# A Mamba-2 mixer on one core: state copies, one skip product, weight subtractions and output weights change their places

### What does this kernel compute?

```python
proj = jnp.einsum('bsd,ed->bse', x, in_proj_w)
gate, hBC, dt = ...                         # 8192, 8192 + 2*8*128, 128 columns
hBC = silu(conv4(hBC) + conv_b)             # causal, 4 taps
hs, Bm, Cm = ...
xch = hs * dt                               # chunks of 128
Y_diag = einsum('bzlhn,bzshn,bhzls,bzshp->bzlhp', Cc, Bc, L, xch)
states = einsum('bzlhn,bhzl,bzlhp->bzhpn', Bc, decay_states, xch)
Y_off  = einsum('bzlhn,bzhpn,bhzl->bzlhp', Cc, prev, exp(A_cum))
Y = Y_diag + Y_off + hs * D                 # hs * D is the skip product
g = Y * silu(gate)
out = g * rsqrt(mean over the group of g*g + EPS) * norm_w
return einsum('bsi,oi->bso', out, out_proj_w)
```

### Which lines change?

Four moves, with the arithmetic as it was. (1) In chunk 0, VectorE copies the new state out of PSUM before the additions of that chunk, and not after them. (2) The skip product of the last tile runs on VectorE, ahead of these copies, and not on GpSimd. (3) In chunks 1 to 3 GpSimd's first `low_part` waits until the square tree of the chunk before has ended on VectorE. (4) The first four output weight tiles of a later group are handled at steps 4, 6, 8 and 9, and not at 6, 7, 8 and 9.

```diff
--- before.py
+++ after.py
@@ -94,6 +94,7 @@
     return pe.matmul(out, ll, rh, start=False, stop=stop)
 
 
+OUT_STEPS = (4, 6, 8, 9)
 OUT_FIRST = 4
 
 
@@ -781,8 +782,8 @@
                     act.wait_ge(hs_turned, hs_s * q + 1)
                     act.activation(Btok[:, :, :], duo[1][:, :].rearrange("p (c n) -> p c n", n=P),
                                    ACT.Copy).then_inc(b_moved, 1)
-                if q and q % B == 0 and 6 <= n < CT:
-                    out_high(q // B, n - 6)
+                if q and q % B == 0 and n in OUT_STEPS:
+                    out_high(q // B, OUT_STEPS.index(n))
                 if q == Q - 1:
                     for t in {7: (0, 1)}.get(n, ()):
                         n1.norm(act, t)
@@ -919,7 +920,6 @@
             pool.wait_ge(small_in[q % 2], 64 * (q // 2) + 64)
             decayed(q, 0)
             skip_of(q, GT - 2)
-            skip_of(q, GT - 1)
             for c in range(BT_):
                 if 0 < c < last_chunk:
                     pool.wait_ge(off_mm, OFFS * q + c)
@@ -927,6 +927,7 @@
                     pool.tensor_tensor(per(state[:, :]), per(state[:, :]), factor(q, EAL, c),
                                        ALU.mult).then_inc(st_dec, 1)
                 if c:
+                    pool.wait_ge(tree, 3 * (BT_ * q + c))
                     low_part(gate_item(q + 1, 2 * c + 2))
                 low_part(gate_item(q + 1, 2 * c + 3))
                 if c:
@@ -1017,6 +1018,13 @@
             dve.wait_ge(wo_high, GT * g + t + 1 - OUT_FIRST)
             dve.scalar_tensor_tensor(out=wol[:, t, :], in0=wraw[:, t % 2, :], scalar=normw[:, t:t + 1],
                                      in1=plain(woh[:, t, :]), op0=ALU.mult, op1=ALU.subtract).then_inc(wo_low, 1)
+
+        def skip_last(q):
+
+            dve.wait_ge(skip_in[q // B % 2], 32 * (q // B // 2) + 32)
+            dve.wait_ge(hs_turned, hs_s * q + CT - 1)
+            dve.tensor_scalar(uT[:, GT - 1, :], uT[:, GT - 1, :], skip[:, q // B % 2, 2 * GT - 2:2 * GT - 1], None,
+                              ALU.mult)
 
         def rest(q, c):
 
@@ -1159,8 +1167,8 @@
                         n1_moments(3)
                         n1.variance(dve, 1)
                         n1.sum_offset(dve, 0)
-                if q and q % B == 0 and n >= 6:
-                    out_low(q // B, n - 6)
+                if q and q % B == 0 and n in OUT_STEPS:
+                    out_low(q // B, OUT_STEPS.index(n))
             mask(q, 0)
             mixed(q, 0)
             values(q, GT - 2)
@@ -1193,24 +1201,26 @@
                     dve.wait_ge(off_scaled, OFFS * q + c)
                     dve.tensor_tensor(uT[:, :, cs], uT[:, :, cs], ea[:, :, :], ALU.add).then_inc(base_s, 1)
                     dve.wait_ge(base_s, OFFS * q + c)
+                if c == 0:
+                    skip_last(q)
+                    dve.wait_ge(st_mm, OFFS * q + 1)
+                    if q:
+                        dve.wait_ge(off_mm, OFFS * q)
+                    for i in range(2):
+                        last = dve.tensor_copy(half(state, i), state_bank[i][:, :])
+                    last.then_inc(st_new, 1)
+                    dve.wait_ge(skipped, (GT - 1) * (q + 1))
+                    dve.wait_ge(st_new, OFFS * q + 1)
                 dve.wait_ge(diag_mm, n + 1)
-                if c == 0:
-                    dve.wait_ge(skipped, GT * (q + 1))
                 for i in range(2):
                     last = dve.tensor_tensor(uT[:, 4 * i:4 * i + 4, cs], tiles(duo[i][:, :]),
                                              uT[:, 4 * i:4 * i + 4, cs], ALU.add)
                 last.then_inc(y_s, 1)
-                if c < last_chunk:
+                if 0 < c < last_chunk:
                     dve.wait_ge(st_mm, OFFS * q + c + 1)
-                    if c:
-                        dve.wait_ge(st_dec, (OFFS - 1) * q + c)
+                    dve.wait_ge(st_dec, (OFFS - 1) * q + c)
                     for i in range(2):
-                        if c:
-                            last = dve.tensor_tensor(half(state, i), half(state, i), state_bank[i][:, :], ALU.add)
-                        else:
-                            if q:
-                                dve.wait_ge(off_mm, OFFS * q)
-                            last = dve.tensor_copy(half(state, i), state_bank[i][:, :])
+                        last = dve.tensor_tensor(half(state, i), half(state, i), state_bank[i][:, :], ALU.add)
                     last.then_inc(st_new, 1)
                 dve.wait_ge(y_s, n + 1)
                 dve.wait_ge(gate_silu, GT * (q + 1))
```

### Where does the old version spend its time?

How to read it: one execution, slowest core, us unless ns; L and a number is a source line. 1 busy time by engine, 2 the same in 40 slices (tenths; PEclk the granted TensorE clock), 3 DMA queues, 4 the chain that set the end, 5 groups by cost and what they waited for, 6 DMA issues and landing times.

```text
span 2675.9 us, 37640 instructions
## 1 busy us (share of the span) xinstructions
PE 2536.7 (95%) x13167; PEld 2028.1 (76%) x13167; DVE 2012.0 (75%) x2888; ACT 1704.0 (64%) x3515; POOL 1213.8 (45%) x843
## 2 busy tenths in 40 slices
PE   6999999999999999999999997899989999999996
PEld 5787777777787777777777776688778888888874
DVE  4777877877877878778778779754477787778777
ACT  5767667667667667667667666899344555545553
POOL 2645645645646646536536644100443344334422
PEclk9999999999999999999999998999999999999998
DMA  5434334334334334333333432443101110001000
GB/s 172 122 97 137 115 100 138 100 112 133 99 120 128 104 116 123 113 113 114 125 109 117 126 116 99 122 118 95 50 24 40 40 40 33 18 30 40 16 1 32
DMA packets 168905, 244.04 MB, mean 91 GB/s; under 512 B 47632, under 2 KB 115344, under 8 KB 158352
## 3 DMA queue, kind: packets, MB, share of 16 engines
q1 hardware_dynamic: 168720, 241.65, 28.7%
HBM read 236.36 MB, written 5.24 MB: 90 GB/s over the span
## 4 chain that ended last, share of the span: by engine, by line
PE 74%; DVE 14%; POOL 5%; issue 4%; ACT 2%; DMA 0%; SPq 0%; DVEq 0%; POOLq 0%; ACTq 0%
PE mb L92 12%; PE mb L94 11%; PE mb L93 11%; PE bank L92 7%; PE bank L94 7%; PE bank L93 7%; PE pair L1991 3%; PE mb L589 3%; PE mb L601 3%; PE mb L611 2%; DVE tmp L954 2%; POOL uT L874 2%; DVE hs L982 2%; PE mb L469 1%; DVE sgT L994 1%
## 5 line engine op out<-in xcount | busy, mean ns | idle before, releaser
L852 POOL TENSOR_TENSOR in_wl<-ring,in_wh 128x512 fp32r<-128x512 f32 x288 | 419.6, 1458 | 585.5 <-ACT in_wh L643 585.1
L92 PE MATMUL mb<-xh,in_wh 128*128 128x512 f32 x1152 | 478.8, 416 | 3.3 <-POOL in_wl L852 1.6
L954 DVE SCALAR_TENSOR_TENSOR tmp<-mb,cw,tmp 128x511 f32<-128x511 f32 (+2 forms) x480 | 357.3, 747 | 138.1 <-ACT tmp L767 126.1
L94 PE MATMUL mb<-xh,in_wl 128*128 128x512 f32 x1152 | 456.1, 396 | 0.0
L93 PE MATMUL mb<-xl,in_wh 128*128 128x512 f32 x1152 | 455.7, 396 | 0.0
L653 ACT ACTIVATE mix<-mix,msmall 128x128 f32<-128x128 f32 x1024 | 306.2, 389 | 44.5 <-DMA mix<-row_decays 44.3
L767 ACT ACTIVATE tmp<-mb,cw 128x512 f32<-128x512 f32 x160 | 124.6, 779 | 273.8 <-PE mb L94 273.8
L1803 POOL TENSOR_TENSOR qk<-ra,rb 128x512 f32<-128x512 f32 x80 | 103.0, 1287 | 377.2 <-DVE rb L2092 377.2
L92 PEld LDWEIGHTS mb<-xh,in_wh 128*128 128x128 f32 x1152 | 217.7, 189 | 57.2 <-issue 14.5
L94 PEld LDWEIGHTS mb<-xh,in_wl 128*128 128x128 f32 x1152 | 216.9, 188 | 51.9
L93 PEld LDWEIGHTS mb<-xl,in_wh 128*128 128x128 f32 x1152 | 217.6, 189 | 46.8 <-issue 4.1
(11 more groups left out here) (287 smaller groups left out, 6087.7 us busy)
## 6 DMA issues: line engine op xcount, KB each, us to landing
ring<-in_w_in SPq DMA_DIRECT2D x288, 256.0 KB, 4.0
mix<-row_decays SPq DMA_DIRECT2D x64, 1024.0 KB, 5.6
tmp<-exp_rows SPq DMA_DIRECT2D x96, 256.0 KB, 3.9
wraw<-in_w_out SPq DMA_DIRECT2D x64, 256.0 KB, 4.7
wqkv<-in_w_qkv SPq DMA_DIRECT2D x8, 1536.0 KB, 6.5
q<-in_codes SPq DMA_DIRECT2D x14, 768.0 KB, 6.4
am<-in_scales SPq DMA_DIRECT2D x28, 384.0 KB, 5.1
wo<-in_w_o SPq DMA_DIRECT2D x8, 1024.0 KB, 4.8
```

What stands on the lines that cost most here:

```text
L92: pe.matmul(out, lh, rh, start=start, stop=False)
L94: return pe.matmul(out, ll, rh, start=False, stop=stop)
L852: pool.tensor_tensor(wl[:, it % 2, :], ring[:, it % RING, :], plain(wh[:, it % 2, :]), ALU.subtract).then_inc(w_low, 1)
L954: ins = dve.scalar_tensor_tensor(out=tmp[:, n % TMP, a:], in0=step_bank[n % 4][:, 0:512 - a], scalar=cw[:, n, TAPS - 1 - a:TAPS - a], in1= ...
```

### How long did it take before?

| | |
|---|---|
| measured, median of 3 | 2674.93 us |
| profiled execution, its own time | 2677.65 us |
| span of its profile | 2675.9 us |
| TensorE clock granted, share of full | 0.989 |
| TensorE (PE) busy | 2536.7 us, 95% |
| VectorE (DVE) busy | 2012.0 us, 75% |
| ScalarE (ACT) busy | 1704.0 us, 64% |
| GpSimd (POOL) busy | 1213.8 us, 45% |
| chain that ended last | PE 74%, DVE 14%, POOL 5%, issue 4%, ACT 2% |

### Faster or slower?

The kernel needs nearly the same time, 0.22% less.

The changed kernel took 2669.87 us (median of 8 runs, 2662.66 to 2672.72) against 2675.24 us before (8 runs, 2670.59 to 2680.65). The ratio is 0.9978, 95% interval 0.9969 to 0.9988: faster by 0.2%, 5 to 6 us, where 23 us were forecast. The range of the forecast (2638 to 2666) does not hold it.

What follows compares the result with a forecast made beforehand. The prediction took TensorE, busy 95% of the span, to bound the kernel, so only its idle time could be given back: 17 + 8 + 3 - 5 = 23 us, so about 2652 us, range 2638 to 2666.

Steps and rivals of the forecast that it cites:

- State copies ahead: First chunk of the 16 mixer blocks: TensorE's 20.0 us wait for the state copies nearly vanishes, taken as 17 us.
- Subtractions behind the tree: Last chunk's square tree: with GpSimd's subtractions behind it, 8 us of TensorE's 11.7 us wait is given back.
- Output weights sooner: Wait for silu's uT, 10.6 us: spreading VectorE's four extra weight steps gives perhaps 3 us in seven blocks.
- The deduction: New waits, at GpSimd's decayed copy beside the moved product and the second chunk's diagonal product: 5 us taken back.
- The feared loss: In 16 blocks VectorE's new skip product stretches GpSimd's decayed copy by 2.2 us, 35 us in all: about 2682 us.

### Why was the prediction wrong?

**The main cause.** In six of the seven blocks that handle output weights (2, 4, ... 14 without 10) the change puts GpSimd's state decay (it scales the state in place) ahead of VectorE's mix product (`mix` times `BTt` for the next diagonal product), by 0.31 to 0.63 us. The mix product, 2.28 us before, then takes 3.99 us. With VectorE's multiplication by the gate before it, which GpSimd's decayed copy stretches (2.6 to 2.9 us, 1.23 when undisturbed), it delays the scaled rows, VectorE's scaling of TensorE's product with the state, for which TensorE's next diagonal product waits. That wait rose from 8.2 to 23.8 us, and TensorE's matmuls took 7.2 us longer at a lower granted clock, about 5 us of it behind three of the new waits. With only the state decay held back until the mix product has ended, the kernel took 2656.04 us against 2669.87. That is 18.6 us below the kernel before, where the forecast had 23.

**State copies ahead: right as to the wait.** Of TensorE's 20.0 us wait for the state copies 17 us were to go, as VectorE makes them ahead of the additions; 17.1 went. As forecast, the additions end in time too: only the last block waits for them, 2.9 us.

**Subtractions behind the tree: right, and a little small.** GpSimd's weight subtractions were to leave VectorE's square tree undisturbed and give back 8 us of TensorE's wait for it; 9.7 went (11.7 to 2.0). In block 8's last chunk the tree fell from 3.62 to 1.47 us. With the copies and the skip product moved alone the wait fell too, to 8.7 us, so not all of the 9.7 need be the subtractions'.

**Output weights sooner: right.** 3 us of the wait for silu's uT forecast, 2.9 measured (10.6 to 7.7). With the subtractions and the output weights moved alone the kernel took 2664.69 us, a gain of 9.9 us.

**The deduction: the step that failed.** The prediction took 5 us back for new waits, among them since "the second chunk's diagonal product has little slack behind VectorE". That was the place, but the waits there measured 15.6 us and not 5 at most, and 7.2 us of longer matmul time, for which no term stood, came on top: 22.8 us for 5. That GpSimd's decay would start ahead of VectorE's mix product and stretch it was not foreseen. The rows from which the first chunk was read are of block 9, an odd one, where the product has slack: VectorE's scaled rows end 7.33 us after the copies' start and TensorE does not wait. In six of the seven weight blocks they end after 10.4 us or more. Two rows of block 8 in the trace of the kernel before pointed to it, VectorE's mix product of 2.28 us at 926.36 and GpSimd's decay of 3.68 us at 926.72: GpSimd was second by 0.36 us (by 0.64 in block 9). TensorE's product with the state, which releases the decay, was to come 1.3 us sooner and did (1.30). VectorE's mix product came only 0.63 us sooner, as the decayed copy stretched the gate product in front of it. With the copies and the skip product moved alone the kernel took 2676.69 us, a ratio of 1.001: all their gain was turned into the new wait and the longer matmul time.

**The feared loss: right kind, wrong victim.** The strongest way to a loss was that VectorE's new skip product would stretch GpSimd's decayed copy by 2.2 us in each block. The copy beside it stayed at its length (1.91 us in block 9 and 2.29 in block 8, before and after; mean of all such copies 1.97 us before, 2.00 after). In block 9 the skip product took 2.21 us beside it instead of 0.71, in idle time where it cost nothing. The loss came from the same kind of meeting, with VectorE as the one stretched.

**The clock, which no term had.** Outside the last block the waits given back were of about 1 us and had no fall of the clock behind them; six of the seven new ones are 2.7 to 3.0 us, and behind three of these the clock fell; in block 2 the granted clock was 0.71 over the next 3 us, in part at 1.2 and not 2.4 GHz. These three falls cost about 5 us. The rest of the 7.2 stands elsewhere, 2.8 us of it ahead of the mixer's first chunk, where the change has not yet acted. With the decay held back the new waits were 1.0 to 1.4 us and had no fall behind them, and the busy time of the same 13167 matmuls fell from 2543.9 to 2538.1 us. The Trainium skill, page "TensorE: Matmul & The Clock Gate", section "What's actually happening", describes two rates, 1.2 and 2.4 GHz, chosen by how busy TensorE has lately been; the trace agrees in that the clock was 1.00 up to the idle stretch and fell behind it.

### What carries over to other kernels?

Before an engine's work is moved sooner, list what it releases on the other engines, and look for pairs of VectorE and GpSimd work on SBUF that start within the time by which things move: who starts first there decides which of the two is stretched. Where waits of about 1 us turn into fewer waits of near 3 us, the change can cost more than the sum of the waits says, if the clock falls behind it. And a stage whose blocks are of two kinds is to be read in one block of each kind; the odd blocks of this kernel show only the gain, and the weight blocks took most of it back.

### What did the runs show of the hardware that was not expected?

For VectorE and GpSimd instructions with two inputs in SBUF the order of start decides which one is stretched, down to small leads: mix product and decay took 2.28 and 3.68 us with VectorE first by 0.36 us, 3.99 and 2.15 with GpSimd first by 0.31; gate product and decayed copy took 1.25 and 2.90 us with VectorE first by 0.12. For VectorE's skip product, which has one such input, the rows give no such rule: it took 0.71 us in block 8, begun 0.70 us behind a skip product of GpSimd, and 2.21 us in block 9, begun 0.02 us ahead of the decayed copy. The spread of the times goes with the waits of near 3 us: the five runs with the decay held back lie within 2.5 us (clock 0.988 to 0.990), the eight of the changed kernel within 10.1 (0.985 to 0.989; the two fastest, 2662.66 and 2664.51 us, both at 0.989), and the eleven with only the copies and the skip product moved within 16 (0.984 to 0.989). Not each wait of 2.7 us has a fall of the clock behind it: block 8's diagonal product took 1.97 us after a wait of 2.71, and block 2's took 2.61 after the same wait.
